# Starting VectorE's loop at the sum, and a pair's third score stage one step late

**Profiler page.** The page is one execution under the profiler, slowest core; times in us unless marked ns, Lnnn a source line. Parts: engine busy times, 40 slices in busy tenths (PEclk is TensorE's granted clock), DMA queues, the critical chain, the costliest instruction groups (busy, mean ns, idle before and its releaser), DMA issues.

```text
span 2256.7 us, 37220 instructions
## 1 busy us (share of the span) xinstructions
PE 2141.4 (95%) x11844; PEld 1553.5 (69%) x11844; DVE 960.9 (43%) x3780; ACT 842.0 (37%) x2130; POOL 862.7 (38%) x958
## 2 busy tenths in 40 slices
PE   9999999999999999989999979799999999999998
PEld 4455555555555555646656546389999999999956
DVE  3435555554555555464555614122222222222236
ACT  5646546545645545555465212011111111111110
POOL 3426536535445445445365320502323232323232
PEclk9999999999999999999999979799999999999999
DMA  9300001100000000000001301047887877787841
GB/s 323 99 1 11 9 23 57 38 31 21 24 17 20 33 6 12 31 7 15 20 18 59 144 11 38 18 163 259 265 268 256 276 253 270 256 277 256 289 120 57
DMA packets 101980, 245.43 MB, mean 109 GB/s; under 512 B 22917, under 2 KB 78436, under 8 KB 93489
## 3 DMA queue, kind: packets, MB, share of 16 engines
q1 hardware_dynamic: 75696, 223.83, 27.4%
q0 software_dynamic: 26112, 19.55, 5.3%
HBM read 193.71 MB, written 87.91 MB: 125 GB/s over the span
## 4 chain that ended last, share of the span: by engine, by line
PE 80%; issue 6%; DVE 3%; POOL 3%; ACT 3%; DMA 2%; another core or an unknown queue 2%; POOLq 0%; DVEq 0%; ACTq 0%
PE bank L1897 17%; PE bank L1489 9%; PE bank L1910 9%; PE bank L1536 7%; PE bank L1512 6%; PE bank L1500 5%; PE bank L1526 5%; PE bank L1800 5%; PE bank L1480 4%; PE bank L1812 3%; POOL prob L636 3%; DMA acc<-ebr,token_r 2%; ACT pT L741 1%; PE bank L1578 1%
## 5 line engine op out<-in xcount | busy, mean ns | idle before, releaser
L636 POOL TENSOR_TENSOR prob<-prob,rsum 128x128 f32<-128x128 f32 (+3 forms) x512 | 365.9, 745 | 574.9 <-DVE rsum L1043 572.7
L1897 PE MATMUL bank<-pT,big_w 128*128 128x160 f32 x3072 | 438.2, 299 | 0.0
L1897 PEld LDWEIGHTS bank<-pT,big_w 128*128 128x128 f32 x3072 | 422.7, 190 | 0.1
L641 POOL DMA_INDIRECT disp<-send,slot x288 | 289.1, 1004 | 214.1 <-DVE slot L1237 126.4
L686 POOL DMA_INDIRECT acc<-qk,token_e x64 | 99.2, 1549 | 510.9 <-ACT qk L917 170.1
L758 ACT ACTIVATE prob<-prob,negmax 128x512 f32<-128x512 f32 (+3 forms) x512 | 280.5, 552 | 0.0
L741 ACT ACTIVATE pT<-bank 128x512 f32<-128x512 f32 (+1 forms) x384 | 189.6, 525 | 232.7 <-PE bank L1512 224.0
L1035 DVE CUSTOM_DVE_ANT_0 prob<-bank,bias 128x512 f32<-128x512 f32 (+3 forms) x512 | 217.0, 486 | 97.4 <-PE bank L1500 71.2
L1489 PE MATMUL bank<-xT,big_w 128*128 128x512 f32 x512 | 236.8, 605 | 10.0 <-ACT pT L741 4.9
L910 ACT ACTIVATE pT<-bank 128x480 f32<-128x480 f32 x128 | 73.1, 571 | 458.7 <-PE bank L1897 447.7
L1362 DVE TENSOR_TENSOR pT<-pT,bank 128x480 f32<-128x480 f32 x128 | 83.7, 654 | 336.3 <-PE bank L1897 324.9
(11 more groups left out here) (197 smaller groups left out, 2496.2 us busy)
## 6 DMA issues: line engine op xcount, KB each, us to landing
big_w<-ew SPq DMA_DIRECT2D x64, 1536.0 KB, 6.9
big_w<-ew SPq DMA_DIRECT2D x64, 768.0 KB
disp<-send SPq DMA_DIRECT2D x1, 10272.0 KB, 36.6
xT<-disp SPq DMA_DIRECT2D x64, 160.5 KB
disp<-send,slot POOLq DMA_INDIRECT x288
x<-x SPq DMA_DIRECT2D x8, 512.0 KB
x_d<-x SPq DMA_DIRECT2D x8, 512.0 KB, 3.0
hT_d<-hT SPq DMA_DIRECT2D x8, 512.0 KB, 2.7
```

The lines of the kernel that those rows point to most:

```text
L636: i = g.tensor_tensor(pr, pr, rsum[:, n, t:t + 1].to_broadcast([P, COLS[t]]), ALU.mult)
L641: g.indirect_dma_start(out=disp, out_offset=bass.IndirectOffsetOnAxis(ap=slot[:, t, k:k + 1], axis=0), in_=send[:, t, :], in_offset=None, ...
L1897: i = mm(bank[2 * half + 1 - part][:, q * CAP:(q + 1) * CAP], w1[:, c, f * P:(f + 1) * P], xbT[:, c], start=(c == 0), stop=(c == C - 1), s ...
```

**Starting point.**

| what | value |
|---|---|
| time, median of 3 runs | 2260.98 us (2260.44 to 2262.34) |
| the profiled execution's own time | 2258.41 us |
| its span | 2256.7 us |
| PE busy | 2141.4 us (95%) |
| DVE busy | 960.9 us (43%) |
| ACT busy | 842.0 us (37%) |
| POOL busy | 862.7 us (38%) |
| chain that ended last, by engine | PE 80%, issue 6%, DVE 3%, POOL 3%, ACT 3% |

**Task.**

```python
scores = jnp.einsum('bihd,bjhd->bhij', q, k) * scale + bias[None]
scores = jnp.where(causal[None, None], scores, jnp.float32(-1e+30))
attn = jax.nn.softmax(scores, axis=-1)
out = jnp.einsum('bhij,bjhd->bihd', attn, v).reshape(b, n, H * DH)
return out @ Wo + bo
...
x = x + _layernorm(_L0_attn_ref(_layernorm(x, axis=-1), ...), axis=-1)
x = x + _layernorm(_L0_ffn_ref(_layernorm(x, axis=-1), ...), axis=-1)
x = x + _layernorm(_L1_attn_ref(_layernorm(x, axis=-1), ...), axis=-1)
x = x + _layernorm(_L1_ffn_ref(_layernorm(x, axis=-1), ...), axis=-1)
```

**Change tried.** The sum moves from the end of VectorE's loop to its beginning. A pair's third bias round (L2), its last exponentials (F03, F13) and the reciprocals (J0, J1) move to the next step. Two of six transposed units of a pair, T02 and T10 (`LENT`), leave the ring for the banks of the second score stage of the same step. The order of all parts in a step changes, and with it the slots of the later layers' parts; GpSimd's sends take six steps of up to 6 instead of seven of up to 5, and their end is waited for before the last pair's multiplications.

```diff
--- before.py
+++ after.py
@@ -225,7 +225,7 @@
         att_order, x_normed = sem("att_order"), sem("x_normed")
         ring_psum, ring_ready = sem("ring_psum"), sem("ring_ready")
         l1T_psum, l1T_ready, qp_psum, qp_ready = sem("l1T_psum"), sem("l1T_ready"), sem("qp_psum"), sem("qp_ready")
-        scores, biased, exped = sem("scores"), sem("biased"), sem("exped")
+        scores, biased, exped, exped_late = sem("scores"), sem("biased"), sem("exped"), sem("exped_late")
         rsum_ready, probs = sem("rsum_ready"), sem("probs")
         wo_psum = sem("wo_psum")
 
@@ -277,37 +277,38 @@
 
         RING_BANKS = 4, 5
         BIAS_FREE = -2, 0, 2
+        LENT = (0, 2), (1, 0)
 
         def score_banks(hp, u):
 
             return ((0, 1), (2, 3))[(hp + u) % 2]
 
-        SENDS = -(-T * TOPK // (HP - 1))
-
-
-        TENSOR_AT = {(2, 'k'): ('ffn_T',), (3, 'q'): ('ffn',), (4, 'e'): ('gram',), (5, 'b'): ('t1',), (5,
-                   'q'): ('state',), (5, 'k'): ('rows',), (6, 'k'): ('l1o_T',), (6, 'e'): ('l1wo',), (0,
+        SENDS = -(-T * TOPK // (HP - 2))
+
+
+        TENSOR_AT = {(2, 'e'): ('ffn_T',), (3, 'q'): ('ffn',), (4, 'k'): ('gram',), (4, 'e'): ('t1',), (5,
+                   'b'): ('state',), (6, 'q'): ('rows',), (7, 'b'): ('l1o_T',), (7, 'q'): ('l1wo',), (0,
                    'k'): ('moe_T',), (0, 'e'): ('logits',)}
-        SCALAR_AT = {(2, 'k'): ('ffn_T',), (5, 'b'): ('gram',), (6, 'k'): ('l1o_T',), (0, 'k'): ('moe_T',), (0,
+        SCALAR_AT = {(2, 'e'): ('ffn_T',), (4, 'k'): ('gram',), (7, 'q'): ('l1o_T',), (0, 'k'): ('moe_T',), (0,
                    'e'): ('gates',)}
-        VECTOR_AT = {(1, 'A'): ('wo_norm',), (1, 'C'): ('x1_sum',), (2, 'B'): ('x1_norm',), (3, 'B'): ('ffn_sum',
-                   'ffn_norm'), (4, 'A'): ('x2_sum',), (4, 'B'): ('x2_norm',), (4, 'C'): ('t1',), (5, 'C'): ('state',
-                   'l1_sum'), (6, 'A'): ('l1_norm',), (6, 'C'): ('l1o_sum',), (7, 'B'): ('l1o_norm',), (7,
-                   'C'): ('x3_sum',), (0, 'A'): ('x3_norm', 'gates1'), (0, 'B'): ('gates2',), (0, 'C'): ('slots',)}
-        X_AT = {(2, 'C'): 'means', (4, 'B'): 'rsqrt', (6, 'A'): 'scale'}
-
-
-        RING_AT = {(1, 'b'): (('V', 4),), (2, 'k'): (('V', 5),), (3, 'k'): (('V', 6),), (4, 'e'): (('V', 7),), (5,
-                   'b'): (('L', 0), ('L', 1)), (5, 'k'): (('Q', 0), ('Q', 1)), (6, 'e'): (('X', 0),), (7, 'b'): (('X',
-                   1), ('V', 0)), (7, 'k'): (('V', 1),), (0, 'e'): (('V', 2), ('V', 3))}
+        VECTOR_AT = {(1, 'A'): ('wo_norm',), (1, 'B'): ('x1_sum',), (2, 'C'): ('x1_norm',), (3, 'B'): ('ffn_sum',
+                   'ffn_norm', 'x2_sum'), (4, 'A'): ('x2_norm', 't1'), (5, 'C'): ('state',), (6, 'A'): ('l1_sum',), (6,
+                   'B'): ('l1_norm',), (7, 'A'): ('l1o_sum', 'l1o_norm'), (7, 'B'): ('x3_sum',), (7,
+                   'C'): ('x3_norm',), (0, 'A'): ('gates1',), (0, 'C'): ('gates2', 'slots')}
+        X_AT = {(4, 'A'): 'means', (5, 'A'): 'rsqrt', (6, 'A'): 'scale'}
+
+
+        RING_AT = {(1, 'b'): (('V', 4),), (2, 'q'): (('V', 5),), (4, 'b'): (('V', 6),), (4, 'q'): (('V', 7),), (5,
+                   'b'): (('L', 0), ('L', 1)), (5, 'k'): (('Q', 0), ('Q', 1)), (6, 'k'): (('X', 0),), (7, 'b'): (('X',
+                   1),), (7, 'e'): (('V', 0), ('V', 1)), (0, 'b'): (('V', 2),), (0, 'e'): (('V', 3),)}
         EARLY_RING = (("X", 0), ("X", 1), ("P", 0, 0), ("P", 0, 1), ("V", 0), ("V", 1), ("P", 1, 0), ("V", 2),
                       ("P", 1, 1), ("V", 3))
 
 
-        TENSOR_STEP = ('b', 'S0', 'S1', 'T00', 'T01', 'S2', 'T02', 'T10', 'T11', 'T12', 'q', 'P0', 'P1', 'k', 'O', 'e')
-        SCALAR_STEP = ('b', 'T00', 'T01', 'T02', 'T10', 'T11', 'T12', 'E00', 'q', 'E01', 'E02', 'P0', 'E03', 'P1', 'E10',
-                       'E11', 'k', 'E12', 'E13', 'O', 'e')
-        VECTOR_STEP = ('R0', 'R1', 'R2', 'A', 'B', 'I0', 'C', 'I1')
+        TENSOR_STEP = ('b', 'P0', 'S0', 'S1', 'q', 'T00', 'P1', 'T01', 'T02', 'T10', 'T11', 'S2', 'T12', 'k', 'O', 'e')
+        SCALAR_STEP = ('b', 'F03', 'F13', 'P0', 'q', 'E00', 'T00', 'E01', 'P1', 'T01', 'T02', 'T10', 'T11', 'E02', 'T12',
+                       'E10', 'E11', 'k', 'O', 'e', 'E12')
+        VECTOR_STEP = ('L2', 'J0', 'J1', 'R0', 'R1', 'A', 'B', 'C')
 
         def step_parts(order, g):
 
@@ -355,8 +356,45 @@
             n = ring_number(a, key) + 1 - back
             return n if a == "early" or (a[0] is None and a[1] == 0) else at(a, RING_UNITS, n)
 
+        def lent(key, last):
+
+            return key[0] == "T" and key[2:] in LENT and not (last and key[1] == 0)
+
+        def own_units(numbers, last=False):
+
+            return [n for key, n in numbers.items() if not lent(key, last)]
+
+        OWN_FIRST, OWN_LOOP, OWN_LAST = own_units(RING_FIRST), own_units(RING_LOOP), own_units(RING_LAST, True)
+        assert len(OWN_FIRST) % 2 == 0 and len(OWN_LOOP) % 2 == 0
+
+        def is_last(a):
+
+            return a != "early" and a[0] is None and a[1] == B - 1
+
+        def ring_turn(a, key):
+
+            if a == "early":
+                return EARLY_RING.index(key)
+            if a[0] is None and a[1] == 0:
+                return OWN_FIRST.index(RING_FIRST[key])
+            return (OWN_LAST.index(RING_LAST[key]) if is_last(a) else OWN_LOOP.index(RING_LOOP[key]))
+
+        def ring_back(a, key):
+
+            if a == "early":
+                return 2
+            turn = ring_turn(a, key)
+            if a[0] is None and a[1] == 0:
+                return RING_FIRST[key] - ([n - len(EARLY_RING) for n in range(len(EARLY_RING))] + OWN_FIRST)[
+                    turn + len(EARLY_RING) - 2]
+            if is_last(a):
+                return RING_LAST[key] - ([n - RING_UNITS for n in OWN_LOOP] + OWN_LAST)[turn + len(OWN_LOOP) - 2]
+            return RING_LOOP[key] - ([n - RING_UNITS for n in OWN_LOOP] + OWN_LOOP)[turn + len(OWN_LOOP) - 2]
+
         def ring_bank(a, key):
-            return bank[RING_BANKS[ring_number(a, key) % 2]]
+            if lent(key, is_last(a)):
+                return bank[score_banks(key[1], 1)[LENT.index(key[2:])]]
+            return bank[RING_BANKS[ring_turn(a, key) % 2]]
 
         def step_pairs(a, g, following):
 
@@ -629,7 +667,8 @@
 
             def normalise(a, n):
 
-                pool.wait_ge(exped, at(a, H * T, (n + 1) * T))
+                pool.wait_ge(exped, at(a, H * (T - 1), (n + 1) * (T - 1)))
+                pool.wait_ge(exped_late, at(a, H, n + 1))
                 pool.wait_ge(rsum_ready, at(a, H, n + 1))
                 for t in range(T):
                     pr = prob[:, n % 4, P_AT[t]:P_AT[t] + COLS[t]]
@@ -660,11 +699,12 @@
             def iteration(a, r, following):
                 slots_wait(r)
                 for g in range(1, HP):
+                    if g == HP - 1:
+                        sent(r)
                     for s in range(2):
                         normalise(a, 2 * g + s)
                     for j in range((g - 1) * SENDS, min(g * SENDS, T * TOPK)):
                         send_rows(j // TOPK, j % TOPK)
-                sent(r)
                 if following is not None:
                     for n in range(2):
                         normalise(following, n)
@@ -756,7 +796,7 @@
                     act.wait_ge(biased, at(i, H * T, 2 * T * (n // 2) + ((1, 3, 4, 7), (2, 5, 6, 8))[n % 2][k]))
                     at_t = slice(P_AT[t], P_AT[t] + COLS[t])
                     a.activation(prob[:, n % 4, at_t], prob[:, n % 4, at_t], ACT.Exp, bias=negmax[:, n, t:t + 1],
-                                 scale=-1.0, accum_out=psumm[:, n, t:t + 1]).then_inc(exped, 1)
+                                 scale=-1.0, accum_out=psumm[:, n, t:t + 1]).then_inc(exped_late if k == 3 else exped, 1)
 
 
             def probs_out(a_, g, s, u):
@@ -833,6 +873,8 @@
                     elif part[0] == "E":
                         if now is not None:
                             exps(now[0], 2 * now[1] + int(part[1]), [int(part[2])])
+                    elif part[0] == "F":
+                        exps(prev[0], 2 * prev[1] + int(part[1]), [int(part[2])])
                     else:
                         out_evac(a_, g, prev[1])
 
@@ -849,8 +891,9 @@
             ring_evac("early", ("V", 2))
             pair_evac("early", ("P", 1, 1), 1, 1)
             ring_evac("early", ("V", 3))
-            for n in range(2):
-                exps(first, n)
+            for part in SCALAR_STEP:
+                if part[0] == "E":
+                    exps(first, int(part[1]), [int(part[2])])
             for g in (*range(1, HP), 0):
                 step(first, g, None, (None, 1))
                 if g == 4:
@@ -864,6 +907,9 @@
                     step((b, 1), g, (b, 0), (b, 2))
             for g in range(1, HP):
                 step(last, g, (None, B - 2), None)
+            for part in SCALAR_STEP:
+                if part[0] == "F":
+                    exps(last, H - 2 + int(part[1]), [int(part[2])])
             for s in range(2):
```

(42 more changed lines are left out.)

**Outcome.** The kernel needs nearly the same time, 0.37% more.

The changed kernel took 2268.63 us (median of 8 runs, 2265.46 to 2274.02), the kernel before 2260.62 us beside it (8 runs, 2258.70 to 2262.34): a ratio of 1.0037, 95% interval 1.0026 to 1.0048. It is slower by 8 us; 26 us less were forecast. The profiled execution took 2272.03 us, its span 2270.0 us.

The account below looks back on a forecast made before the run. TensorE, busy 95% of the span, was taken as the bound, so only holes in its attention loop could be won: 30 - 9 + 5, about 26 us less, giving 2235 us, range 2219 to 2250 us.

Parts of the forecast that it names:

- The turn of VectorE's loop: VectorE's turn-back, once per batch: beginning the loop at the sum wins TensorE about 5 us in six turns, 30 us.
- One to two us per batch: Behind the sum: late third score stage and four GpSimd multiplications (3.08 us) precede the first transposes; about 9 us lost.
- A pair's last exponentials: Attention loop: extra time for a pair's last exponential and two borrowed banks win some 5 us of small waits.
- the wait for GpSimd's multiplications, which was to shrink: Transposes waiting for GpSimd, 7.8 us in 800 us before; among the small waits of which some 5 us were to go.
- The way that was named for a slower end: Late third stage makes GpSimd's 3.08 us per head last in nearly every step: about 2286 us; chance of slower 0.11.

**Why the prediction was wrong.**

**The main cause: GpSimd's row sends make TensorE's signals late, more often in the new order, and the new order takes away the time in which a late signal did no harm.** With the sends of the attention part left out of both kernels, the changed one took 2215.32 us and the kernel before 2251.57 us: the change is then worth 36 us. With them it cost 8 us (2268.63 against 2260.62 us). The sends take back 44 us (each pair on one chip, the two pairs on different ones; as ratios, 0.984 without the sends and 1.0037 with them). The traces show how: in bursts of sends, TensorE's semaphore updates come up to 5 us after the end of their matmuls, 182 us in sum in the changed kernel and 44 us before, and in the attention part never outside the bursts. In the kernel before, two projections of queries and keys (3.7 us together) or more stood between a pair's last transposes and its output product, and ScalarE's copy, which waits for the transposes' signal, had that time: the product started 3.68 us or more behind the transposes in 60 of 61 cases. The change puts the projections ahead of the transposes, so that the product can follow at once; it starts within 1 us in 41 of 61 cases. The bursts lay over the end of those transposes before the change too (48 of 61 cases, 36 of 61 after): what is new is that the signals there are later (in one step looked at, 2.5 instead of 0.4 us) and that the slack is gone. In one such place per turn the product waited 2.44 us and then ran in 4.03 instead of 2.37 us, at a granted clock of 0.58 instead of 1.00. Five turns of the changed kernel took 803.7 us with the sends and 763.8 us without: TensorE was idle for 28.0 us more and, with the same matmuls, busy for 11.9 us longer. The kernel before lost 15.5 us in all to the sends (2267.05 against 2251.57 us on one chip). That the late signals carry the whole of the loss is read from these traces; no run kept the sends and had its signals on time.

**The second cause: the last batch has nothing behind its last step to hide the late round.** There the last pair's third bias round stood behind all of VectorE's later-layer work; TensorE waited 7.3 us, and its next 48 matmuls took 13.3 instead of 10.6 us. With the sends left out it waited as long (7.25 us), so this is a loss of its own. With that round alone moved forward the changed kernel took 2259.98 instead of 2270.33 us on the same chip, which is level with the kernel before (ratio 0.9995, 0.9984 to 1.0007). In a run on another chip the same edit gave a shorter last batch too (160.9 instead of 167.2 us), but turns of 162 to 166 us and 2285.23 us in all; why is open.

Point by point:

- *The turn of VectorE's loop costs TensorE about 5 us in each of six turns, 30 us, and starting at the sum (VectorE's addition of the bias to the output projection) hides it.* Right in mechanism, a little too large. That part alone, put into the kernel before, won 22.9 us (2244.18 against 2267.05 us); a turn went from 161.1 to 157.0 us. A part came back as other waits of TensorE: in 800 us, 5.4 us for ScalarE to empty a bank, which is new, and 2.3 us more for GpSimd. The turn itself still costs VectorE 2.8 to 2.9 us, under an idle wait. The Trainium skill says in "Runtime: NRT & Kernel Launch", section "Instruction fetch mechanics", that a taken branch whose target is outside the instruction window forces a fetch before execution goes on; the traces agree with idle times of 2.75 and 2.81 us at the turn that no semaphore ended. That they are such a fetch no run here shows.
- *One to two us per batch are given back behind the sum, because the late third round and one head's four multiplications (3.08 us together) must follow it.* Mis-sized: the transposes started 2.3 us late, and the lower clock took 0.5 us in them and about 1 us in the projection behind them, nearly 4 us in all. The step counted the wait and left out the clock behind it, though the same effect had been read in the trace before.
- *A pair's last exponentials, done a step later, and the two score banks that transposes borrow win some 5 us of small waits.* Without the sends a turn of the changed kernel is 7.3 us shorter than one of the kernel before (152.8 against 160.1 us); 4.1 us are the sum's, so the rest of the change, late stage, banks and new order together, is worth an estimated 3 us a turn, some 19 us in six, more than was forecast. This is from one trace each, on different chips. With the sends nothing of it is left, and the wait for GpSimd's multiplications, which was to shrink, is 15.9 instead of 7.8 us in 800 us.
- *What failed* is that the forecast took every other hand-over between engines as unchanged: it put the loss there at nothing and gave no reason. It priced the stages that were moved, and never asked what slack they take with them. The projections no longer stand between the last transposes and the output product, and the late signals that GpSimd's sends cause, fewer before and hidden by those projections, now hold TensorE up: with the sends, five turns took 39.9 us longer than without. Nor did it look at the last batch, which has the same order without the next batch's work to fill it and took 167.2 instead of 154.7 us.
- *The way that was named for a slower end*, GpSimd's multiplications last in nearly every step, is not what happened: TensorE waited for them 11 times in 800 us, 15.9 instead of 7.8 us.

The late signals are not seen in the engine's own rows. The Trainium skill says in "Perfetto Trace Analysis", section "Tensor Engine Instruction (MATMUL, LD_WEIGHTS)", that a matmul's end in the profile is an estimate and that the semaphore is updated only once its result is acknowledged; the trace agrees that the two can part, by 2.5 and 4.9 us for the last transposes and the next batch's transposes of a step with sends, and by 0.01 us in the same step without them.

Left open: what in a send holds TensorE's signals back (its issue, its descriptors or its data) was not tried, and why a larger part of them is late in the changed kernel (128 of 343 against 51 of 273) is not known; nor was an order of the changed kernel with all sends in harmless places.

**What to carry to other kernels.**

When an order of work is changed, list for each hand-over between engines how much time lay in it before and how much lies in it now, and what that time had been hiding, above all where bursts of DMA issues lie. A wait that ends on nothing the profile names, behind matmuls that have long ended, is a reason to compare the semaphore's update with the matmul's end, and to take the suspected burst out once on both sides. Look at a pipeline's last turn by itself: work that was moved one step later has no next step to hide in.

**What the runs showed of the hardware.**

While GpSimd issues indirect DMAs one behind another, TensorE's semaphore updates can come up to 5 us late (up to 1280 us, 128 of 343 in the bursts of the changed kernel, none of 615 outside). Before the change it was 51 of 273. ScalarE's came on time, and so did VectorE's up to 1280 us; in the longer bursts behind, 11 of 32 of VectorE's were 0.5 to 4.1 us late in the kernel before. Leaving 224 of 288 sends out took 15.5 us off the kernel before (2251.57 against 2267.05 us), and brought the changed kernel's ratio from 1.0037 to 0.9764, each on its own chip. A hole of 2.3 us and one of 7.3 us were both followed by matmuls that ran in part at the lower of TensorE's two clock levels (1.2 and 2.4 GHz): four transposes in 1.11 instead of 0.6 us (granted clock 0.59), and 48 matmuls in 13.3 instead of 10.6 us (granted clock 0.79 instead of 1.00).
